# The second bias of eight experts: one product per node tile in place of one per expert

### Which function is being tuned?

```python
probs = jax.nn.softmax(logits, axis=-1)
rw, re = jax.lax.top_k(probs, TOP_K)
rw = rw / jnp.maximum(rw.sum(-1, keepdims=True), 1e-12)
combine = jnp.zeros((N, E), tokens.dtype).at[jnp.arange(N)[:, None], re].set(rw)
out = tokens
for e in range(E):
    h = jax.nn.gelu(tokens @ w1[e] + b1[e], approximate=False)
    y = h @ w2[e] + b2[e]
    out = out + combine[:, e:e + 1] * y
```

### Which lines change?

The routing weights of a batch are written a second time as f16, three groups of eight columns: high part, low part, high part. TensorE turns them (24 rows by 128 nodes per tile), ScalarE copies them out, and a single product per node tile with a 24-row matrix of biases (high, high, low part) goes into the second half of bank 2. VectorE adds it to the node rows. The bias product at the head of each down product is gone. The routing weights are turned two steps after the batch's first, and the tiles' biases follow in that and the next three steps.

```diff
             def down(b, e, h):
...
-                    pe.matmul(of, onesq[:, :], b2p[:, e * D:(e + 1) * D], start=True, stop=False)
                     for f in range(2):
                         for m, (ph, pw) in enumerate(PAIRS):
                             mm = pe.matmul(of, hTp[ph][:, k % 2, f, (j + c) * P:(j + c + 1) * P], w2p[pw][:, e, f, :],
-                                           start=False, stop=(f == 1 and m == 2))
+                                           start=(f + m == 0), stop=(f == 1 and m == 2))
...
+            def bias_turned(b, u):
+                pe.wait_ge(b_parts, b + 2)
+                pe.wait_ge(e_s3, scored(u))
+                for j in range(of_batch[b]):
+                    mm = pe.transpose(bank[2][0:XK, D:2 * D].bitcast(F16)[:, j * P:(j + 1) * P], chl[:, j, :], identh[:, :])
+                mm.then_inc(m_bias_turned, 1)
+
+            def bias(b, j, u):
+                pe.wait_ge(m_bias_sb, b + 1)
+                pe.wait_ge(e_s3, scored(u))
+                if j:
+                    pe.wait_ge(m_bias, NB * b + j)
+                pe.matmul(bank[2][:, D:2 * D], cT[:, j * P:(j + 1) * P], b2s, start=True, stop=True).then_inc(m_bias_y, 1)
...
                 if s + 2 < NS:
+                    if s - 2 in FIRST:
+                        pe.wait_ge(m_bias_sb, FIRST[s - 2] + 1)
+                    if biased_before(s):
+                        pe.wait_ge(m_bias, biased_before(s))
                     spread(s + 2)
+                if s in BIAS_AT:
+                    bias(*BIAS_AT[s], s)
...
+            def bias_turned_sb(b):
+                act.wait_ge(m_bias_turned, b + 1)
+                if b:
+                    act.wait_ge(m_bias_y, NB * b)
+                act.copy(cT[:, 0:of_batch[b] * P], bank[2][0:XK, D:2 * D].bitcast(F16)[:, 0:of_batch[b] * P]
+                         ).then_inc(m_bias_sb, 1)
...
-                dve.tensor_tensor(comb[:, b % 2, 0:n, :], s_, wide(r_), ALU.mult).then_inc(m_comb, 1)
-                dve.wait_ge(m_comb, b + 1)
+                c_ = comb[:, b % 2, 0:n, :]
+                link(dve.tensor_tensor(c_, s_, wide(r_), ALU.mult))
+                if b:
+                    dve.wait_ge(m_bias_turned, b)
+                c3 = chl[:, 0:n, :].rearrange("p j (a e) -> p j a e", a=3)
+                link(dve.tensor_copy(c3[:, :, 0:3:2, :], c_.rearrange("p j (a e) -> p j a e", a=1).to_broadcast([P, n, 2, X])))
+                dve.tensor_tensor(c3[:, :, 1, :], c_, c3[:, :, 0, :], ALU.subtract).then_inc(b_parts, 1)
...
+            def add_bias(b, j, adds):
+                dve.wait_ge(m_bias_y, NB * b + j + 1)
+                dve.wait_ge(m_add, adds)
+                a_ = acc[b % 2][:, j, :]
+                dve.tensor_tensor(a_, a_, bank[2][:, D:2 * D], ALU.add).then_inc(m_bias, 1)
+                biased[0] = NB * b + j + 1
...
                 if 0 <= s + 1 < NS:
+                    if s - 1 in BIAS_AT:
+                        dve.wait_ge(m_bias_y, biased_before(s))
                     edge_scores(s + 1)
...
                         window_end(g)
+                if s in BIAS_AT:
+                    b, j = BIAS_AT[s]
+                    adds = half_index(*ADD_AT[s], len(halves(b)) - 1) + 1
+                    add_bias(b, j, adds)
...
-                    dve.wait_ge(loaded["b2"], 16 * 2)
-                    link(dve.memset(b2p, 0.0))
-                    link(dve.tensor_copy(b2p[0:1, :], stageb[0:1, :]))
-                    link(dve.tensor_copy(b2p[32:33, :], stageb[32:33, :]))
-                    dve.tensor_tensor(b2p[32:33, :], stageb[32:33, :], b2p[32:33, :], ALU.subtract).then_inc(b_parts, 1)
+                    dve.wait_ge(loaded["b2"], 16 * 3)
+                    link(dve.memset(third[:, :], 1.0))
+                    link(dve.memset(third[0:2 * X, :], 0.0))
+                    link(dve.tensor_copy(b2s, stageb))
+                    link(dve.tensor_tensor(stageb, stageb, b2s, ALU.subtract))
+                    link(dve.tensor_tensor(stageb, stageb, b2s, ALU.subtract))
+                    link(dve.tensor_scalar(stageb, stageb, third[0:XK, :], None, ALU.mult))
+                    dve.tensor_tensor(b2s, stageb, b2s, ALU.add).then_inc(b_parts, 1)
```

More of the change, by code:

```diff
@@ L114, in graph_layer @@
         free = 2 * WE
-        b2p = big[:, free:free + X * D // 2].bitcast(F16)
-        free += X * D // 2
+        XK = 3 * X
+        b2s = big[0:XK, free:free + D // 2].bitcast(F16)
+        free += D // 2
+        cT = big[0:XK, free:free + NB * P // 2].bitcast(F16)
+        free += NB * P // 2
+        chl = big[:, free:free + NB * XK // 2].bitcast(F16).rearrange("p (j k) -> p j k", j=NB)
+        free += NB * XK // 2
         PE_ = 2
@@ L124, in graph_layer @@
                   for n in range(2)]
-        stageb = big[0:33, free:free + X * D]
+        stageb = big[0:XK, free:free + D]
         free += 4 * PE_ * D
@@ L128, in graph_layer @@
                   for n in range(2)]
-        assert X * D <= 4 * PE_ * D and free + 4 * (D + 1) <= 2 * W * P
+        assert free + 4 * (D + 1) <= 2 * W * P
         wraw = big[:, 0:8 * D].rearrange("p (n c) -> p n c", n=8)
@@ L370, in graph_layer @@
         started = sb("started", [P, 6])
+        third = sb("third", [P, 1])
         banks = [ctx.enter_context(nc.psum_tensor(f"banks{n}", [P, 1024], F32)) for n in range(4)]
@@ L383, in graph_layer @@
         (s_hot, s_col, s_colsb, s_base, s_v, s_rank, s_max, s_b, s_a, s_a12, s_perm, s_rec, s_dest,
-         s_turned, s_list) = (sem("s_" + k) for k in (
+         s_turned) = (sem("s_" + k) for k in (
              "hot", "col", "colsb", "base", "v", "rank", "max", "b", "a", "a12", "perm", "rec", "dest",
-             "turned", "list"))
+             "turned"))
         s_row = [sem(f"s_row{i}") for i in range(2)]
@@ L390, in graph_layer @@
         std_done, rstd_done = sem("std_done"), sem("rstd_done")
-        (n_xn, n_xt, n_xnT, n_wh, n_fd, n_hi, n_less, n_lo, n_bias, n_sum, n_mean, n_var, n_ones) = (
-            sem("n_" + k) for k in ("xn", "xt", "xnT", "wh", "fd", "hi", "less", "lo", "bias", "sum", "mean", "var",
+        (n_xn, n_xt, n_xnT, n_wh, n_fd, n_less, n_lo, n_bias, n_sum, n_mean, n_var, n_ones) = (
+            sem("n_" + k) for k in ("xn", "xt", "xnT", "wh", "fd", "less", "lo", "bias", "sum", "mean", "var",
                                     "ones"))
@@ L413, in graph_layer @@
         w_hi, w_lo, b_parts = sem("w_hi"), sem("w_lo"), sem("b_parts")
[L414 to L417, removed]
+        m_st, m_ag, m_sd, m_rs, m_x2, m_acc, m_xt, m_xhi, m_xlo, m_lg, m_lcopy, m_diff, m_ex = (
+            sem("m_" + k) for k in ("st", "ag", "sd", "rs", "x2", "acc", "xt", "xhi", "xlo", "lg", "lcopy", "diff", "ex"))
+        m_up, m_g, m_hi, m_lo, m_y, m_add = (sem("m_" + k) for k in ("up", "g", "hi", "lo", "y", "add"))
+        m_bias_turned, m_bias_sb, m_bias_y, m_bias = (
+            sem("m_" + k) for k in ("bias_turned", "bias_sb", "bias_y", "bias"))
         m_out = [sem(f"m_out{i}") for i in range(2)]
@@ L460, in graph_layer, with biased_before @@
         FIRST = {F_AT[b]: b for b in range(NBAT)}
+        BIAS_AT = {F_AT[b] + 2 + j: (b, j) for b in range(NBAT) for j in range(of_batch[b])}
+        assert NB == 4 and all(n == NB for n in of_batch[:-1])
+        def biased_before(u):
+            return sum(t < u for t in BIAS_AT)
         def slot(b, e):
@@ L601, in _ @@
                     sp.wait_ge(w_lo, 2 * PIECES)
-                    for n in (0, 32):
-                        sp.dma_start(stageb[n:n + 1, :], b2.rearrange("(a e) d -> a (e d)", a=1)
-                                     ).then_inc(loaded["b2"], 16)
+                    for n in range(3):
+                        sp.dma_start(stageb[n * X:(n + 1) * X, :], b2).then_inc(loaded["b2"], 16)
                 if s + 1 in A_AT:
@@ L752, in node_row @@
                     act.activation(tabh[q][:, D + 1:D + 2], valid[:, 0:1], ACT.Copy, scale=0.0)
-                act.copy(tabh[q][:, 0:D], of[:, 0:D]).then_inc(n_hi, 1)
+                act.copy(tabh[q][:, 0:D], of[:, 0:D])
                 act.activation(tab[q][:, D + 1:D + 2], of[:, D:D + 1], ACT.Copy, scale=valid[:, i:i + 1])
@@ L931, in _ @@
                     hidden_hi(*UP_AT[s])
+                if s - 2 in FIRST:
+                    bias_turned_sb(FIRST[s - 2])
                 if s + 2 < NS:
@@ L1269, in norm_turned @@
                     pe.wait_ge(m_lcopy, b)
+                    pe.wait_ge(m_bias, NB * b)
                 for i in range(n):
@@ L1338, in _ @@
                     turn(s + 2)
+                if s - 2 in FIRST:
+                    bias_turned(FIRST[s - 2], s)
                 if 0 <= s < NS:
@@ L1882, in add @@
                     dve.wait_ge(m_add, i + 1 - len(halves(b)))
+                if biased[0]:
+                    dve.wait_ge(m_bias, biased[0])
                 for c in range(n):
@@ L1887, in add @@
                 ins.then_inc(m_add, 1)
+            biased = [0]
```

(2 more changed lines are left out.)

### Where does the old version spend its time?

One profiled execution on the slowest core, in us unless ns is written; L12 is line 12 of the kernel. 1 busy time (PEld: TensorE's weight loads), 2 busy tenths in 40 slices (PEclk: granted clock), 3 DMA queues, 4 the chain that ended last, 5 costly groups with the idle time before them and its releaser, 6 DMA issues.

```text
span 1974.5 us, 39876 instructions
## 1 busy us (share of the span) xinstructions
PE 1630.6 (83%) x13588; PEld 1240.8 (63%) x13588; DVE 1639.2 (83%) x3786; ACT 977.7 (50%) x2300; POOL 1027.9 (52%) x988
## 2 busy tenths in 40 slices
PE   3688886678986888888778888889898888799998
PEld 2567674566774666666556666656565666566666
DVE  5999998955777788877889999999999999976655
ACT  5432222223332333332357676758676767655565
POOL 3000001837777776766777777777676767700000
PEclk9898988897997889989789999999999999999999
DMA  6021111235664554443333434333433336930000
GB/s 194 7 76 50 65 61 47 59 102 159 195 187 112 147 140 122 111 106 98 102 102 97 109 99 105 93 102 94 102 99 97 94 99 86 88 36 12 12 12 14
DMA packets 121473, 182.19 MB, mean 92 GB/s; under 512 B 21506, under 2 KB 91918, under 8 KB 121230
## 3 DMA queue, kind: packets, MB, share of 16 engines
q0 software_dynamic: 45312, 120.06, 26.5%
q1 hardware_dynamic: 75920, 59.25, 9.6%
HBM read 152.43 MB, written 26.63 MB: 91 GB/s over the span
## 4 chain that ended last, share of the span: by engine, by line
DVE 48%; PE 30%; issue 12%; ACT 3%; DVEq 3%; DMA 1%; POOL 1%; SPq 1%; ACTq 0%
DVE mloc L1691 6%; PE banks L1296 6%; PE banks L1312 5%; DVE scr L1713 4%; DVE work L1885 3%; DVE big L1872 3%; DVE big L1591 3%; PE banks L1097 2%; PE banks L1216 2%; DVE big L1586 2%; DVE work L1591 2%; PE banks L1106 2%; DVE work L1669 2%; DVE scr L1535 2%; PE banks L1035 2%
## 5 line engine op out<-in xcount | busy, mean ns | idle before, releaser
L692 POOL DMA_INDIRECT work<-table,tiles x904 | 942.4, 1043 | 345.0 <-issue 249.9
L1312 PE MATMUL banks<-big 128*128 128x256 f16 x2352 | 314.4, 276 | 0.3 <-issue 0.3
L1296 PE MATMUL banks<-scr,big 128*128 128x512 f16 (+1 forms) x1248 | 275.2, 370 | 3.0 <-issue 2.7
L1181 PE MATMUL banks<-work,scr 128*128 128x257 f16 x904 | 259.9, 287 | 5.4 <-DVE scr L1713 5.4
L1182 PE MATMUL banks<-work,scr 128*128 128x256 f16 x904 | 261.1, 289 | 0.0
L1183 PE MATMUL banks<-work,scr 128*128 128x257 f16 x904 | 259.4, 287 | 0.0
L1312 PEld LDWEIGHTS banks<-big 128*128 128x128 f16 x2352 | 232.3, 99 | 32.7 <-issue 0.4
L828 ACT ACTIVATE work<-banks 128x1024 f16<-128x1024 f16 x113 | 115.6, 1023 | 250.6 <-DVE mloc L1691 250.5
L1713 DVE SCALAR_TENSOR_TENSOR scr<-scr,gg,banks 128x257 f32<-128x257 f32 x452 | 216.9, 480 | 17.1 <-PE banks L1183 8.0
L1296 PEld LDWEIGHTS banks<-scr,big 128*128 128x128 f16 x1248 | 117.2, 98 | 123.7 <-issue 8.9
L1872 DVE TENSOR_TENSOR big<-big 128x1024 f16<-128x1024 f32 (+1 forms) x104 | 120.8, 1161 | 72.6 <-ACT big L908 71.1
(11 more groups left out here) (347 smaller groups left out, 3552.5 us busy)
## 6 DMA issues: line engine op xcount, KB each, us to landing
work<-table,tiles POOLq DMA_INDIRECT x904
scr<-normed_cols SPq DMA_DIRECT2D x98, 128.0 KB, 2.8
table<-big SPq DMA_DIRECT2D x49, 129.0 KB, 2.2
normed_rows<-scr SPq DMA_DIRECT2D x49, 128.5 KB, 2.7
big<-normed_rows SPq DMA_DIRECT2D x49, 128.5 KB, 3.0
normed_cols<-big SPq DMA_DIRECT2D x49, 128.0 KB, 1.7
xs<-in_x_dram SPq DMA_DIRECT2D x4, 1536.0 KB, 15.4
out_dram<-work SPq DMA_DIRECT2D x48, 128.0 KB, 2.4
```

What stands on the lines that cost most here:

```text
L692: pool.indirect_dma_start(G[:, r, j, :], None, table, bass.IndirectOffsetOnAxis(ap=col[:, t:t + 1], axis=0)).then_inc(rows_in[r // GS], 16)
L1181: pe.matmul(of[:, 0:D + 1], hi, Gh[:, r, j, 0:D + 1], start=(j == 0), stop=False)
L1296: mm = pe.matmul(bank[5 + f][:, 0:n * P], w1p[pw][:, e, h, f * P:(f + 1) * P], x2p[b % 2][px][:, h, 0:n * P], start=(h + m == 0), stop=(h ...
L1312: mm = pe.matmul(of, hTp[ph][:, k % 2, f, (j + c) * P:(j + c + 1) * P], w2p[pw][:, e, f, :], start=False, stop=(f == 1 and m == 2))
```

### How fast was the old version?

| | before |
|---|---|
| time, median of 3 | 1971.0 us (1969.23 to 1971.67) |
| the profiled execution | 1976.22 us, span 1974.5 us |
| VectorE (DVE) busy | 1639.2 us, 83% |
| TensorE (PE) busy | 1630.6 us, 83% |
| ScalarE (ACT) busy | 977.7 us, 50% |
| bias products (L1309) | 392, 108.2 us busy, mean 276 ns |
| additions of expert outputs (L1885) | 392, 169.3 us busy, mean 477 ns |
| chain that ended last | DVE 48%, PE 30% |

### Did it help?

Slower: a run takes 0.85% more time than it did.

The changed kernel takes 1987.0 us (median of ten executions, 1980.99 to 1987.85) against 1970.1 us before it (also ten); the ratio is 1.0085, with a 95% interval from 1.0071 to 1.0099. That is 16.9 us more. The two profiled executions differ by less (spans of 1974.5 and 1982.7 us), because the profiled one of before took more time than the median of its kernel and the one of after less.

What follows compares the result with a forecast made beforehand. VectorE was taken to set the time beside edges, TensorE behind the last edge. The terms +17.5 - 3.5 - 9 summed to +5 us, giving 1975.5 us, range 1964 to 1986.

Steps and rivals of the forecast that it cites:

- VectorE's work beside the edges would cost 17.5 us in all: While edges are worked on: 32 bias additions cost 14 us, two small operations in each of nine batches 3.6 us.
- the removed products gain nothing beside the edges: At the 66 expert slots beside edges, removed products free only TensorE, which waits for VectorE anyway.
- the preparation of the biases saves 3.5 us: Bias preparation: operations of 0.9, twice 1.2 and 2.3 us give way to short ones, estimated 2 us; 3.5 saved.
- about 9 us are left behind the edges: Behind the last edge: removed products give 14 us; new products and turnings take 2 to 3, normalisation another 2 to 3.
- the normalisation's share: Behind the edges, about two slots of eight: the chain goes by ScalarE's normalisation, taking 2 to 3 us off the gain.
- fall where TensorE is ahead: New waits on the shared bank: said to come where TensorE is ahead, so given nothing.
- The strongest way to the other side: Beside edges, VectorE's waits shrink, absorbing half of 17.5 us; tail keeps 12 us; about 1960 us. Faster by over 0.2%: 0.20.

### Why was the prediction wrong?

**The main cause of the outcome** is VectorE's new work beside the edges. There VectorE sets the time, and it got one addition of 256 columns per node tile (0.420 us each, 49 in the whole kernel) and two small operations per batch (0.195 and 0.192 us), while TensorE, which had room, was relieved. The 58 steps from the first expert slot to the third slot of the eighth batch, of which 29 hold such an addition, took 689.4 us where they had taken 673.1. With that VectorE work alone added to the kernel before, they took 690.4 us, so the waits and the shared bank are not needed to explain the loss. (That this kernel took 1987.4 us and the changed one 1987.0 is chance: the changed kernel loses more behind the edges and less in its preparation and in the last steps of the edges.) The second cause is that the gain behind the edges, 11 us with the bias products merely left out, turned into a loss of 4.5 us.

**That VectorE's work beside the edges would cost 17.5 us in all** held: these 58 steps lost 16.3 us, and at the forecast's prices (0.43 us an addition, 0.2 us a small operation) they should have lost 15.7. By durations, 29 x 0.420 + 8 x 0.387 is 15.3 us. The page "VectorE: DVE Perf Modes" of the Trainium skill, under "The TRN2 errata", has (N + 151) / 0.96 ns for an f32 addition of N columns. Worked out from it, as an estimate, that is 424 ns for 256 columns and 158 ns for one. The runs showed 420 and 154 ns, so the trace agrees within 3%.

**That the removed products gain nothing beside the edges** held to the tenth: with them left out the same 58 steps took 673.1 us, as before.

**That the preparation of the biases saves 3.5 us** held where it stands: 5.8 us became 2.3, and its step took 11.4 us for 15.2. That the kernel as a whole keeps these 3.5 us is not shown, as no run has the new preparation alone. The step behind it took 13.6 us in the profiled execution of before and 11.1 with the products left out and the same preparation; these 2.5 us belong to the execution and not to the change.

**That about 9 us are left behind the edges** failed, and this is the step that put the time outside the range (1964 to 1986 us). The sum priced the removed products at 14 us and the added work and the normalisation's share at 5, and it gave nothing to the new waits, since they "fall where TensorE is ahead". That sentence looked at the stage beside the edges and was then used for both. Behind the edges TensorE is the engine that sets the time, and the stage took 211.1 us where it had taken 206.6, so in place of a gain of 9 us there was a loss of 4.5. Three terms make it up (10.9 - 7.5 - 7.9 = -4.5):

- The waits, put at nothing, cost 7.9 us. In each of the four full batches the first bias product waited 1.17 us for ScalarE's copy, which stood behind a gelu and a cast of the same slot; turning the weights ahead of the up product took 4.9 us off the stage. In three of the batches the bias addition on VectorE, which takes its work in program order, waited for its product (2.4 us in the batch looked at) and held up the statistics, the split and the additions behind it, which cost TensorE 1.0 us each time; putting the addition at the end of the step took another 3.0 us off the stage.
- The added products, turnings and copies took back 7.5 us (203.2 us with both waits gone against 195.7 with the products left out), where 2 to 3 were forecast. An added product costs TensorE 0.32 us and a batch's turnings 0.42 us. For the 17 products and 5 turnings in the stage that is an estimate of 7.5 us. A removed product was worth only 0.11 us.
- The products left out gave 10.9 us, where 14 less the normalisation's 2 to 3 were forecast.

On VectorE it was the wait and not the work: with additions of one column, all waits kept, the stage stayed at 211.0 us, and with additions of full length that wait for no other engine it took 207.1 against 206.6. With both waits taken away the kernel took 1976.7 us, near the forecast of 1975.5, but that is in part luck: behind the edges it gained 3.4 us and not 9, and 3.1 us came from the last steps of the edges, which the forecast had not counted.

**Left out of the forecast** was a small return. In the last steps of the edges, from the third slot of the eighth batch to the ninth batch, after took 3.2 us less than before (68.0 against 71.2). VectorE's waits of over 0.3 us in this stretch sum to 9.4 us before and 4.6 us after; those for ScalarE's copies from the gathered rows are 4.6 and 3.9 of them. The cause stays open. That VectorE merely comes later and so waits less isn't borne out: with its new work alone it came as late, and only 0.7 us came back (70.5 us).

**The strongest way to the other side**, a kernel of 1960 us because VectorE's waits beside the edges shrink when TensorE delivers earlier, did not happen; 673.1 us with and without the products excludes it. The page "Perfetto Trace Analysis" of the Trainium skill says, under "Optimization Strategy", that the most contended engine can change over a kernel's time. The traces agree: in the kernel before, VectorE is busy 187 of 200 us in one stage and TensorE 96 of 100 in the other.

### What carries over to other kernels?

Fewer products are no gain in a stage that another engine sets: look there at what that engine gets in exchange, even if it is only one operation for eight products. In a stage that the relieved engine does set, two things took the gain here, about half each. One is the place of the new work in the queues of the other engines: put a producer ahead of the slot's long work, and an operation that waits for another engine behind all that doesn't need it. The other is the added work on the engine itself: a product put between others cost three times what a removed one had given, so don't price the new by the old. Where one loop serves two stages, price every new wait once for each.

### What did the runs show of the hardware that was not expected?

The duration of a VectorE operation followed its columns and hardly its partitions: an addition on 128 partitions by 256 columns took 0.42 us and one on 24 by 256 took 0.41, while the casts of 1 x 2048 took 1.22 us each and the subtraction of that size 2.28. An f32 addition of 256 columns took 0.420 us whether one operand lay in an accumulator bank (the changed kernel) or both in the large memory (the work added alone). A product of 256 columns at the head of an accumulation took 0.11 us of TensorE's time, and one of as many columns between two groups of products 0.32 us; why is not shown.
